# Reordering TensorE and VectorE within a group of the second attention of a graph network

**Trace summary.** One profiled execution on the slowest core, in us unless ns is written; L12 is line 12 of the kernel. 1 busy time (PEld: TensorE's weight loads), 2 busy tenths in 40 slices (PEclk: granted clock), 3 DMA queues, 4 the chain that ended last, 5 costly groups with the idle time before them and its releaser, 6 DMA issues. The chain is left out here.

```text
span 8015.5 us, 103146 instructions
## 1 busy us (share of the span) xinstructions
PE 6886.9 (86%) x32732; PEld 4128.6 (52%) x32732; DVE 5228.2 (65%) x11418; ACT 1234.5 (15%) x2942; POOL 4633.3 (58%) x4616
## 2 busy tenths in 40 slices
PE   1379999999769999999999999989999878888883
PEld 1136666666535444455555544444444456666662
DVE  8788888888876666644444444444444477777777
ACT  0121111221110000000000045500000032222221
POOL 1005555555457777777777711167777547777760
PEclk9999999999979999999999999999999989999997
DMA  0156666666643333354444544433333554444453
GB/s 8 62 207 169 173 173 173 172 172 171 166 130 100 98 98 98 100 121 131 131 131 131 133 149 164 164 110 103 103 104 103 103 150 117 116 117 117 115 112 97
DMA packets 451736, 1019.67 MB, mean 127 GB/s; under 512 B 122952, under 2 KB 212486, under 8 KB 444573
## 3 DMA queue, kind: packets, MB, share of 16 engines
q0 software_dynamic: 240960, 702.53, 32.7%
q1 hardware_dynamic: 210269, 310.65, 11.9%
HBM read 851.98 MB, written 160.61 MB: 126 GB/s over the span
## 5 line engine op out<-in xcount | busy, mean ns | idle before, releaser
L786 PE MATMUL psum<-rows,oh 128*128 128x257 f32 (+2 forms) x7040 | 2212.6, 406 | 310.4 <-DMA rows<-h_tab,src_i 116.1
L813 PE MATMUL psum<-ident,ones 128*128 128x512 bf16 x8096 | 2220.4, 380 | 0.0
L793 DVE TENSOR_TENSOR acc<-acc,psum 128x264 f32 (+2 forms) x2640 | 1106.5, 419 | 1113.4 <-PE psum L786 1062.6
L786 PEld LDWEIGHTS psum<-rows,oh 128*128 128x128 f32 x7040 | 1190.1, 190 | 1192.4 <-issue 322.1
L732 POOL DMA_INDIRECT rows<-qv_tab,src_i x880 | 872.5, 991 | 1229.3 <-SPq L2712 547.5
L1264 POOL DMA_INDIRECT rows<-xh_tab,src_i x880 | 949.5, 1079 | 487.7 <-PE psum L1346 211.8
L813 PEld LDWEIGHTS psum<-ident,ones 128*128 128x128 bf16 x8096 | 785.2, 98 | 692.0 <-issue 7.6
L751 POOL DMA_INDIRECT rows<-h_tab,src_i x880 | 907.2, 1031 | 291.0 <-issue 242.2
L751 POOL DMA_INDIRECT rows<-h_tab,wts x880 | 880.4, 1000 | 268.1 <-issue 243.4
L751 POOL DMA_INDIRECT rows<-hw_tab,rel_i x880 | 859.7, 977 | 283.7 <-issue 220.8
L793 DVE TENSOR_TENSOR kh<-kh,psum 128x257 f32 x880 | 371.4, 422 | 639.8 <-PE psum L786 635.5
(11 more groups left out here) (410 smaller groups left out, 8070.7 us busy)
## 6 DMA issues: line engine op xcount, KB each, us to landing
wts<-hots SPq DMA_DIRECT2D x220, 256.0 KB
hw_tab<-acc SPq DMA_DIRECT2D x50, 1024.0 KB, 4.1
rows<-part_tab SPq DMA_DIRECT2D x50, 512.0 KB, 5.5
hots<-oh SPq DMA_DIRECT2D x74, 256.0 KB, 2.8
rows<-qv_tab,src_i POOLq DMA_INDIRECT x880, 3.7
rows<-h_tab,src_i POOLq DMA_INDIRECT x880, 3.0
rows<-h_tab,wts POOLq DMA_INDIRECT x880, 3.1
rows<-hw_tab,rel_i POOLq DMA_INDIRECT x880, 2.8
```

Source lines behind the costliest of these rows:

```text
L786: nc.tensor.matmul(psum[:, banks[b % len(banks)], 0:row.shape[1]], oh[:, b // GROUP, b % GROUP], row, start=True, stop=True).then_inc(agg_ ...
L793: nc.vector.tensor_tensor(to, to, psum[:, banks[b % len(banks)], 0:width], ALU.add).then_inc(acc_done, 1)
L813: nc.tensor.matmul(bank, ones[:, :].bitcast(BF16)[:, 0:P], busy, start=True, stop=True)
```

**Timings so far.**

| what | value |
|---|---|
| median of 3 runs | 8004.05 us (8002.54 to 8014.91) |
| the profiled execution's own time | 8017.61 us, span 8015.5 us |
| TensorE (PE) busy | 6886.9 us, 86% |
| VectorE (DVE) busy | 5228.2 us, 65% |
| GpSimd (POOL) busy | 4633.3 us, 58% |
| ScalarE (ACT) busy | 1234.5 us, 15% |

**Computes.**

```python
xh = (x @ W).reshape(N, H, D)                 # 6250 nodes, 8 heads of 32
a_src = jnp.einsum('nhd,hd->nh', xh, att_src)
a_dst = jnp.einsum('nhd,hd->nh', xh, att_dst)
e = jax.nn.leaky_relu(a_src[src] + a_dst[dst], NEG_SLOPE)
m = jax.ops.segment_max(e, dst, num_segments=N)
e = jnp.exp(e - m[dst])
denom = jax.ops.segment_sum(e, dst, num_segments=N)
alpha = e / denom[dst]
msg = xh[src] * alpha[:, :, None]
out = jax.ops.segment_sum(msg, dst, num_segments=N).reshape(N, H * D) + bias
```

**Modification.** On TensorE, the edge scores of group g + 2 are formed before the differences of group g + 1, instead of at the head of the next group. The score turn comes first in the group, the transposes come after two sums, the sums go in pairs, and three of the four `keep_busy` products of a group are left out. On VectorE, the first two weighings of a group come before the last addition of the group before, before the reading of the places and before `lower_sums`; `scan_within`, `join_slots` and `lean_scores` take new places.

```diff
--- before.py
+++ after.py
@@ -1361,33 +1361,29 @@
             fall_of_node(pe, 0)
             differences(pe, 0)
             top_of_edges(pe, 0)
-            places = places_of(1)
+            edge_scores(pe, 1, places_of(1))
             for g in groups:
                 more, later = g + 1 in groups, g + 2 in groups
                 if more:
-                    edge_scores(pe, g + 1, places)
+                    turn_scores(pe, g + 1)
                 sums_of(pe, g, range(0, 2))
-                if more:
-                    turn_scores(pe, g + 1)
-                sums_of(pe, g, range(2, 4))
-                if more:
-                    row_of_ends(pe, g + 1)
-                sums_of(pe, g, range(4, 5))
                 if later:
                     places = places_of(g + 2)
                     turn_hot(pe, g + 2)
                 if more:
+                    row_of_ends(pe, g + 1)
+                sums_of(pe, g, range(2, 4))
+                if more:
                     keep_busy(1)
                     spread_bounds(pe, g + 1)
                     fall_of_node(pe, g + 1)
-                sums_of(pe, g, range(5, 7))
+                sums_of(pe, g, range(4, 6))
+                if later:
+                    edge_scores(pe, g + 2, places)
                 if more:
-                    keep_busy(1)
                     differences(pe, g + 1)
                     top_of_edges(pe, g + 1)
-                sums_of(pe, g, range(7, 8))
-                if more:
-                    keep_busy(2)
+                sums_of(pe, g, range(6, 8))
 
 
         def keep_turned(act, g):
@@ -1536,35 +1532,40 @@
             scan_within(dve, 0)
             join_slots(dve, c, 0)
             scan_across(dve, c, 0)
+            lean_scores(dve, c, 1)
             keep_top(dve, c, 0)
+            mine = []
             for g in groups:
-                more = g + 1 in groups
+                more, later = g + 1 in groups, g + 2 in groups
+                weigh_values(dve, g, 0)
+                weigh_values(dve, g, 1)
+                if g > 0:
+                    add(dve, g - 1, 7, mine)
                 if g % 2 == 0:
                     places = acc_places(g * GROUP, RING)
                 mine = places[g % 2 * GROUP:g % 2 * GROUP + GROUP]
                 lower_sums(dve, c, g, mine[0])
-                weigh_values(dve, g, 0)
-                weigh_values(dve, g, 1)
                 if more:
-                    lean_scores(dve, c, g + 1)
+                    scan_within(dve, g + 1)
                 weigh_values(dve, g, 2)
                 c.wait()
                 add(dve, g, 0, mine)
                 if more:
-                    scan_within(dve, g + 1)
-                add(dve, g, 1, mine)
-                if more:
                     join_slots(dve, c, g + 1)
                 weigh_values(dve, g, 3)
+                add(dve, g, 1, mine)
                 add(dve, g, 2, mine)
                 if more:
                     scan_across(dve, c, g + 1)
                 add(dve, g, 3, mine)
                 add(dve, g, 4, mine)
+                if later:
+                    lean_scores(dve, c, g + 2)
+                add(dve, g, 5, mine)
                 if more:
                     keep_top(dve, c, g + 1)
-                for s in range(5, GROUP):
-                    add(dve, g, s, mine)
+                add(dve, g, 6, mine)
+            add(dve, groups[-1], 7, mine)
             dve.wait_ge(acc_done, summed(SLOTS - 1))
 
         stage_of(sync=on_sync, gpsimd=on_gpsimd, tensor=on_tensor, scalar=on_scalar, vector=on_vector)
```

**Effect.** Change in run time: +0.77%.

The changed kernel takes 8072.74 us (median of 8 runs, 8059.6 to 8077.7) against 8008.06 us for the kernel before (8 runs, 7999.76 to 8014.96): a ratio of 1.0077, 95% interval 1.0066 to 1.0088. It is slower. Its profiled execution took 8074.12 us, with a span of 8072.0 us, 56.5 us more than before. The products of the sums now run from 6524.0 to 7891.1 us, where they ran from 6525.1 to 7834.6: all of the difference lies in this attention.

What follows compares the result with a forecast made beforehand. GpSimd's gathers were taken to bound a group at 11.1 us, taken as 11.25 with gathers meeting more weighings, against 12.0 before; 0.75 x 110 = 82 us saved gave 7920 us, between 7855 and 7980.

Steps and rivals of the forecast that it cites:

- The waits for the weighing and for the copy go: TensorE's waits in fifty groups: 37.2 us for VectorE's weighing should largely go, 32.6 us of fall products for ScalarE's copy go.
- 1.0 us of 10.6 off TensorE's busy time: Per group, from earlier transposes and three warming products left out; with VectorE at about 9.4 us, some 10.3 us possible.
- GpSimd can't follow: Per group, eight gathers at 1.090 us with some 0.30 us issue between take 11.1 us; only 0.88 us waiting can shrink.
- The strongest way to the other side: TensorE at half clock in every group, score chain some 12.8 us a group, kernel about 8090 us; slower had chance 0.08.

**Why the prediction was wrong.**

The forecast was 7920 us with 0.85 for faster; 8072.74 us was measured, 0.77% slower than the kernel before and outside the range of 7855 to 7980 us.

**The main cause.** The change moves the edge scores so that they follow, with only two sums in between, the small products that wait for VectorE's scans. Each of the 24 edge products needs a register operation in TensorE's queue, 24 in 3.5 us. Their lead over the products shrank from 2.4 to 1.3 us on the mean, so 12 to 22 of the 24 products, not 5 to 7, started right behind the end of their own operation (55 to 58 ns): 2.29 us from first to last instead of 1.24. It isn't the clock that made them slow: in the 28 of 48 groups where it was 1.00 all the while they took 2.19 us. And a part of every group now ran at half clock, in the group looked at behind these slow products. With constant addresses, which leave the operations out (the scores are then those of other nodes), the changed order took 7874.7 us instead of 8072.7, while the old order stayed at 8010.25 us.

**"The waits for the weighing and for the copy go": right.** The 37.2 us and 32.6 us in fifty groups were gone, and TensorE was busy 99% of the stretch.

**"1.0 us of 10.6 off TensorE's busy time", so some 10.3 us a group by TensorE and VectorE: the step that failed.** It took away the three wide products from the busy time of before and let the rest stand: 9.6 us for TensorE and 9.4 for VectorE (whose 8.8 should read 8.7), and what makes 10.3 of them was not said. In fact 594.1 us of TensorE in 48 groups are 12.4 us a group, 2.8 more than the 9.6 reckoned. Of these 1.05 us are the edge scores. Most of the rest is the clock: at 0.93 of 12.0 us, 1.7 us a group ran at half rate (0.07 x 2 x 12.0); at 0.77 of 12.5 us it was 5.8 us, and work at half rate takes about twice as long (four sums 2.18 us instead of 1.18), so 4.1 us more of it is some 2.0 us lost. By this estimate 9.6 + 1.05 + 2.0 is 12.65, a little above the 12.4 measured. The register operations stood in the trace of the kernel before too, mostly off the path, as they had a lead there; the sum looked only at products.

**"GpSimd can't follow", 11.1 us a group: not the limit of the change, and too high.** In the change GpSimd waited for TensorE instead, 146.1 us in 48 groups and up to 3.5 us at a time. With the register operations gone GpSimd did become the limit: it never idled longer than 0.3 us between gathers, and a group took 10.55 us. The mean gather was then 1.016 us (1.014 in the change), not the 1.090 of before that the bound multiplied.

**The strongest way to the other side: its course and nearly its size came true, its reason only in part.** It had half clock in every group, 12.8 us a group and 8090 us; 12.5 us and 8073 us were measured. It gave as reasons the missing wide products and a longer wait for gathered rows. In the changed kernel TensorE was busy 594.1 of 600 us, and no wait for rows shows in the stretch. The missing products are no sufficient reason: put back at their old places they made it 8193.0 us; put straight ahead of the edge scores they raised the clock to 0.87 and left the time at 8067.0 us; and with the register operations gone the clock was 0.89 without them. In the old order they are worth much, since leaving out just these three cost 133 us (8145.5 us, clock 0.78), but there the edge scores became slower as well (1.88 us). How much of those 133 us each of the two makes is open. Open as well is how the 198 us that the register operations cost in the new order divide: 1.68 us a group, 185 us in 110 groups, lie in the edge scores themselves (2.29 to 0.61), but the better clock and the limit that GpSimd then set are mixed into the sum. Why the clock falls less often without the operations isn't shown either, only that it did: half clock in 29 of 57 groups instead of 48 of 48. Two runs are missing: the operations moved earlier with the right addresses kept, and the edge scores alone put back at their old place in the new order. The three products that were put back also differed from the old ones, in their bank and in a wait for VectorE ahead of them.

**What to carry to other kernels.**

TensorE's queue also prepares addresses here, and that work was hidden only as far as the products came later than it. Before narrow products with register addresses are moved behind a wait, compare the start of their register operations with that of the products (here 2.4 us of lead for 3.5 us of operations), and count the operations as time of the engine where the lead falls short. When a reordering removes all waits of the bounding engine, its busy time per product must be reckoned anew, clock included; a busy share of 99% at a clock of 0.77 was slower than 88% at 0.93.

**What the runs showed of the hardware that was not expected.**

- A register operation ahead of a product on TensorE takes about 0.15 us of its queue (24 in 3.5 us), and no edge product started less than 55 ns behind the end of its own. Edge products with it, once the lead is used up, come 12 in 1.78 us at a granted clock of 1.00; without it, 24 in 0.77 us.
- Taking three products of 512 columns that nothing uses away from each group made the old order 133 us slower. Adding the same three to the new order cost 120 us at their old places, behind the slow edge scores, and nothing measurable straight ahead of them.
- Ahead of the fall of the granted clock to 1.2 GHz in one group of the change, TensorE's records were busy 1.57 of 1.61 us, with products of eight columns that each started behind a register operation.
